# Routed experts: the root of the gate is taken ahead of the square, and its rows come by DMA from a copy in DRAM

## What was changed

The gate moves ahead of the square: relu(u)^2 * cw is computed as (relu(u) * root)^2, with root = cw^0.5. VectorE forms mk = (1 + exp(-logit)) * sum / 2.5 in `lc`, GpSimd raises the whole [128, 256] tile to the power -0.5 (`mhalf` holds -0.5, by which the layer norms also take their roots), and VectorE multiplies by the selection. TensorE transposes the roots in fp32 after the fifth shared unit, ScalarE copies them out of PSUM to [32, 1024], a DMA stores them in DRAM, and one DMA for each expert brings its row of 1024 values back, spread over all 128 partitions (512 KB), into four buffers that lie in parts of `early` and `late` which are no longer needed. The selector matmul goes. In a unit VectorE now does max(u, 0) * root from PSUM in one instruction, ScalarE squares twice from that (a rounded and a full result), and VectorE subtracts. The additions of the shared sums to x for tiles 4 to 7 stand between the first units; the shared expert uses PSUM banks 4 and 5 alone for its up products. GpSimd splits the weights as before.

```diff
+        FF3 = 2 * C1
+
         def cw_landed(n):
 
             return cw_base[n % 4] + 16 * sum(len(cw_rows(m % C1)) for m in range(n % 4, n + 1, 4))
+
+        gates7_dram = nc.dram_tensor("gates7_rows", (E3, TOK), F32, kind="Internal").ap()
+        gF7 = Vc[0:E3, 0:TOK]
+        CW7 = [b_[:, n * TOK:(n + 1) * TOK].rearrange("p (h n) -> p h n", h=2) for b_ in (early, late) for n in range(2)]
+        cw7_base = [cw_landed(FF3 - 4 + n) for n in range(4)]
...
-                    sp.wait_ge(f5["up_lo"], i * 2 + (FF[5] + c - 1))
-                    sp.wait_ge(f5["down_lo"], i * 2 + (FF[5] + c - 1))
-                    sp.dma_start(wring[:, c, 0:2 * W3COLS], w3_in[bass.ds(i * 2 + c, 1)].rearrange("o p n -> (o p) n")
-                                 ).then_inc(f7[f"land{c}"], 16)
+
+            def weights_7(j):
+                sp.wait_ge(f5["up_lo"], FF[5] + j - 1)
+                sp.wait_ge(f5["down_lo"], FF[5] + j - 1)
+                sp.dma_start(wring[:, j % 2, 0:2 * W3COLS], w3_in[j]).then_inc(f7[f"land{j % 2}"], 16)
+
+            def gates_in_7(e):
+                if e >= 4:
+                    sp.wait_ge(f7["act"], 2 * (e - 4) + 2)
+                sp.dma_start(CW7[e % 4], gates7_dram[e:e + 1, :].partition_broadcast(P)).then_inc(cw_land[e % 4], 16)
+
+            sp.wait_ge(f7["gT_ready"], 1)
+            sp.dma_start(gates7_dram, gF7).then_inc(s_stored, 16)
+            sp.wait_ge(s_stored, stored_base + 32)
+            for e in range(4):
+                gates_in_7(e)
+            weights_7(2)
+            for j in range(2, E3 // 2):
+                if j + 1 < E3 // 2:
+                    weights_7(j + 1)
+                gates_in_7(2 * j)
+                gates_in_7(2 * j + 1)
...
             f5, f7 = Fs[5], Fs[7]
+            pool.wait_ge(f7["lread"], 1)
+            pool.tensor_tensor(lc[:, :], lc[:, :], mhalf[:, 0:1].to_broadcast([P, NT * E3]), ALU.pow).then_inc(f7["root"], 1)
             pool.wait_ge(A[6]["pv_full"], NT)
...
             def up_8(n):
-                if n >= 4:
-                    pe.wait_ge(f8["act"], n - 3)
-                up2(ps[:, 4 + n % 4, :], u3[:, n // 2, :, :], n % 2).then_inc(f8["up"], 1)
+                if n >= 2:
+                    pe.wait_ge(f8["act"], n - 1)
+                up2(ps[:, 4 + n % 2, :], u3[:, n // 2, :, :], n % 2).then_inc(f8["up"], 1)
 
             up_8(0)
             up_8(1)
@@ -1032,10 +1053,14 @@
                     up_8(n + 2)
                 pe.wait_ge(f8["h"], n + 1)
                 down_tokens(sbuf_h[:, n % 2, :], n % 2, d3[:, n // 2, :], n < 2).then_inc(f8["down"], 1)
+                if n == 4:
+                    pe.wait_ge(f7["gates"], 1)
+                    for t in range(NT):
+                        ins = pe.transpose(ps[0:E3, 6 + t // 4, (t % 4) * P:(t % 4 + 1) * P],
+                                           ld[:, t * E3:(t + 1) * E3], ident)
+                    ins.then_inc(f7["gT_full"], 1)
             pe.wait_ge(f8["act"], FF[8])
-            gates_T(7, E3)
-            pe.wait_ge(s_sel3, 16)
-            pe.wait_ge(f8["resid"], NT)
+            pe.wait_ge(f7["gT_ready"], 1)
...
                              qT_r[:, xs, half * HALF:(half + 1) * HALF], m == 0, m == 2)
                 ins.then_inc(f7["up"], 1)
-                at_least(f7["h"], n - 1, low - 1)
-                if isinstance(n, int):
-                    chunk = sel3[:, (n // 2) * P:(n // 2 + 1) * P]
-                else:
-                    chunk = sel3[:, bass.ds((n - k) * (P // 2) + (k // 2) * P, P)]
-                mm(ps[:, 2 + k % 2, :], chunk, gT[0:3 * E3, half * HALF:(half + 1) * HALF]).then_inc(f7["cw"], 1)
 
             def down_7(n, low, k, first):
                 c, e, half = k // 4, k // 2 % 2, k % 2
                 if k % 4 == 0:
                     pe.wait_ge(f5["down_lo"], n // 4 + (FF[5] + 1) if isinstance(n, int) else (n - k) // 4 + (FF[5] + c + 1))
                 pe.wait_ge(f5["h_lo"], n + (FF[5] + 1))
+                if first and k == 0:
+                    pe.wait_ge(f8["resid"], 4)
...
-            pe.wait_ge(s_latE, 4)
             for t in range(NT):
-                ins = mm(ps[:, t // 2, (t % 2) * D:(t % 2 + 1) * D], qT[:, 1, tok(t)], L("fc2"), t % 2 == 0, True)
+                if t % 4 == 0:
+                    pe.wait_ge(s_latE, 3 + t // 4)
+                ins = mm(ps[:, 4 + t // 2, (t % 2) * D:(t % 2 + 1) * D], qT[:, 1, tok(t)], L("fc2"), t % 2 == 0, True)
...
-                nc.scalar.activation(sbuf_s[:, n % 2, :], ps[:, 4 + n % 4, :], ACT.Relu).then_inc(f8["act"], 1)
+                nc.scalar.activation(sbuf_s[:, n % 2, :], ps[:, 4 + n % 2, :], ACT.Relu).then_inc(f8["act"], 1)
                 act.wait_ge(f8["act"], n + 1)
                 if n >= 2:
                     act.wait_ge(f8["down"], n - 1)
                 nc.scalar.activation(sbuf_h[:, n % 2, :], sbuf_s[:, n % 2, :], ACT.Square).then_inc(f8["h"], 1)
-            act.wait_ge(f8["h"], FF[8])
-            gates_evac(7, E3)
-
-            def hidden_hi_7(n, k):
-                act.wait_ge(f["h"], n + 1)
-                copy(HH7[:, k, :], H7[0][:, k, :]).then_inc(Fs[5]["h_hi"], 1)
+                if n == 5:
+                    act.wait_ge(f["gT_full"], 1)
+                    copy(gF7.rearrange("p (a n) -> p a n", a=2), ps[0:E3, 6:8, :]).then_inc(f["gT_ready"], 1)
 
             def group_7(base, first):
 
                 for k in range(4):
                     n = base + k
-                    act.wait_ge(f["up"], n + 1)
-                    if not (first and k < 2):
-                        act.wait_ge(f["sq"], n - 1)
-                    nc.scalar.activation(sbuf_s[:, k % 2, :], ps[:, 4 + k, :], ACT.Relu).then_inc(f["act"], 1)
                     act.wait_ge(f["act"], n + 1)
-                    nc.scalar.activation(sbuf_t[:, k % 2, :], sbuf_s[:, k % 2, :], ACT.Square).then_inc(f["sq"], 1)
-                    if not (first and k < 1):
-                        if not first:
-                            act.wait_ge(f["down"], n - 4)
-                        hidden_hi_7(base + (k - 1), (k - 1) % 4)
+                    if not first:
+                        act.wait_ge(f["down"], n - 3)
+                    nc.scalar.activation(HH7[:, k, :], sbuf_t[:, k % 2, :], ACT.Square).then_inc(Fs[5]["h_hi"], 1)
+                    nc.scalar.activation(H7[0][:, k, :], sbuf_t[:, k % 2, :], ACT.Square).then_inc(f["h"], 1)
 
             group_7(0, True)
             with act.Fori(1, FF[7] // 4) as i:
                 group_7(i * 4, False)
-            hidden_hi_7(FF[7] - 1, 3)
-            act.wait_ge(f["down"], FF[7])
             for half in range(2):
+                act.wait_ge(f["down"], FF[7] - 1 + half)
...
-            link(v.tensor_scalar(lb[:, :], lb[:, :], 1.0, None, ALU.add))
+            link(v.tensor_scalar(lb[:, :], lb[:, :], 1.0, 1e37, ALU.add, ALU.min))
...
             link(v.tensor_tensor(rep[:, :], rep[:, :], mk[:, :], ALU.not_equal))
-            link(v.tensor_tensor(lb[:, :], sig[:, :], rep[:, :], ALU.mult))
-            link(v.tensor_reduce(red[:, :], view(lb, E3), AX.X, ALU.add))
-            link(v.reciprocal(red[:, :], red[:, :]))
-            link(v.tensor_scalar(red[:, :], red[:, :], SCALE3, None, ALU.mult))
-            link(v.tensor_tensor(view(ld, E3), view(lb, E3), over(red[:, :], E3), ALU.mult))
-            split(view(ld, E3), E3, f7)
-
-            for t in range(NT):
+            link(v.tensor_tensor(mk[:, :], sig[:, :], rep[:, :], ALU.mult))
+            link(v.tensor_reduce(red[:, :], view(mk, E3), AX.X, ALU.add))
+            link(v.tensor_scalar(red[:, :], red[:, :], 1.0 / SCALE3, None, ALU.mult))
+            v.tensor_tensor(view(mk, E3), view(lb, E3), over(red[:, :], E3), ALU.mult).then_inc(f7["lread"], 1)
+            v.wait_ge(f7["root"], 1)
+            v.tensor_tensor(rep[:, :], rep[:, :], mk[:, :], ALU.mult).then_inc(f7["gates"], 1)
+
+            def shared_residual(t):
 
                 v.wait_ge(f8["down"], FF[8] - 1 + t // 4)
                 residual(7, t, f8["resid"], ps[:, t // 2, (t % 2) * D:(t % 2 + 1) * D], gate(7))
 
             def hidden_lo_7(n, k):
                 v.wait_ge(Fs[5]["h_hi"], n + (FF[5] + 1))
-                v.tensor_tensor(H7[1][:, k, :], H7[0][:, k, :], HH7[:, k, :], ALU.subtract).then_inc(Fs[5]["h_lo"], 1)
-
-            def group_7(base, first):
-
-                for k in range(4):
-                    n = base + k
-                    v.wait_ge(f7["sq"], n + 1)
-                    v.wait_ge(f7["cw"], n + 1)
-                    if not first:
-                        v.wait_ge(f7["down"], n - 3)
-                    v.tensor_tensor(H7[0][:, k, :], sbuf_t[:, k % 2, :], ps[:, 2 + k % 2, :], ALU.mult).then_inc(f7["h"], 1)
+                v.wait_ge(f7["h"], n + 1)
+                v.tensor_tensor(H7[1][:, k % 4, :], H7[0][:, k % 4, :], HH7[:, k % 4, :], ALU.subtract).then_inc(
+                    Fs[5]["h_lo"], 1)
+
+            def group_7(i, first):
+
```

(42 more changed lines are left out.)

## What the kernel has to compute

```python
logits = x @ gate_w.T                      # [1024, 32]
scores = sigmoid(logits)
sb = scores + gate_bias
...                                        # best 2 of 4 groups, then the best 8 of their experts -> topi
wsel = take_along_axis(scores, topi, axis=1)
wsel = wsel / wsel.sum(-1, keepdims=True) * 2.5
cw = zeros((1024, 32)).at[arange(1024)[:, None], topi].add(wsel)
x_lat = x @ fc1_w.T                        # [1024, 128]
h = square(relu(einsum('tl,eil->eti', x_lat, w1)))
h = h * cw.T[:, :, None]                   # the gate of each token and expert
y_lat = einsum('eti,eli->tl', h, w2)
routed = y_lat @ fc2_w.T
shared = square(relu(x @ shared_up_w.T)) @ shared_down_w.T
x = x + tanh(g_ffn[3]) * (shared + routed)
```

## The kernel as it stood

| | |
|---|---|
| median of 3 runs | 892.04 us (891.7 to 894.08) |
| the profiled execution | 888.84 us, its span 886.9 us |
| TensorE busy | 759.0 us (86%) |
| VectorE busy | 585.4 us (66%) |
| ScalarE busy | 434.3 us (49%) |
| GpSimd busy | 329.9 us (37%) |
| the chain that ended last, by engine | PE 46%, DVE 25%, ACT 14%, issue 7%, POOL 6%, DMA 2% |
| 800 to 840 us, in the routed units | PE 40.00, DVE 34.93, ACT 39.24, POOL 17.01 us busy; granted clock 1.00 |

### One profiled run, no edit

One profiled execution on the slowest core, in us unless ns is written; L12 is line 12 of the kernel. 1 busy time (PEld: TensorE's weight loads), 2 busy tenths in 40 slices (PEclk: granted clock), 3 DMA queues, 4 the chain that ended last, 5 costly groups with the idle time before them and its releaser, 6 DMA issues.

```text
span 886.9 us, 15173 instructions
## 1 busy us (share of the span) xinstructions
PE 759.0 (86%) x5416; PEld 579.6 (65%) x5416; DVE 585.4 (66%) x1174; ACT 434.3 (49%) x816; POOL 329.9 (37%) x431
## 2 busy tenths in 40 slices
PE   4987769488889999989999988769764999899996
PEld 3756636356668888778777766548654985566664
DVE  4869432771788886766778646745785436488886
ACT  2453111235345666555554535424337423599995
POOL 5101420252785565724445523445320130034430
PEclk9979769679999999989999979779985559999999
DMA  9600000001445545423333300101000000011101
GB/s 355 206 2 1 1 0 1 1 0 34 131 132 153 174 148 161 136 89 119 120 119 119 95 25 24 37 12 60 1 1 2 5 21 5 1 35 35 47 24 48
DMA packets 24507, 59.51 MB, mean 67 GB/s; under 512 B 3364, under 2 KB 4540, under 8 KB 23836
## 3 DMA queue, kind: packets, MB, share of 16 engines
q1 hardware_dynamic: 24300, 57.61, 20.6%
q0 software_dynamic: 144, 1.05, 0.4%
HBM read 57.50 MB, written 1.15 MB: 66 GB/s over the span
## 4 chain that ended last, share of the span: by engine, by line
PE 46%; DVE 25%; ACT 14%; issue 7%; POOL 6%; DMA 2%; ACTq 1%; DVEq 0%; POOLq 0%
PE ps L571 43%; ACT kpair_r L1088 4%; ACT act_s L1392 3%; DVE x L1498 3%; DVE xn L1420 2%; ACT probs_r L1088 2%; POOL ctx L455 2%; DVE st L1501 2%; DVE hid_h L1721 1%; DVE hid_h_r L1602 1%; POOL probs_r L432 1%; DVE probs L1533 1%; DVE mid_t L1715 1%; DVE vpair L1469 1%; DVE mx L1532 1%
## 5 line engine op out<-in xcount | busy, mean ns | idle before, releaser
L571 PE MATMUL ps<-qT_r,probs_r 128*128 128x512 f32 x768 | 233.3, 407 | 10.8 <-POOL probs_r L432 5.0
L571 PEld LDWEIGHTS ps<-qT_r,probs_r 128*128 128x128 f32 x768 | 145.4, 193 | 45.2 <-POOL probs_r L432 7.3
L432 POOL TENSOR_TENSOR probs_r<-wring,probs_r 128x512 fp32r<-128x512 f32 x72 | 99.1, 1377 | 46.4 <-ACT probs_r L1088 45.4
L571 PE MATMUL ps<-probs_r 128*128 128x512 f32 x288 | 106.3, 410 | 11.5 <-DVE hid_h_r L1602 11.0
L1088 ACT ACTIVATE probs_r<-wring 128x512 fp32r<-128x512 f32 (+1 forms) x128 | 67.7, 530 | 49.5 <-PE ps L571 41.9
L571 PE MATMUL ps<-xn_r,probs_r 128*128 128x512 f32 x288 | 91.5, 400 | 0.0
L410 POOL TENSOR_SCALAR ve<-mv 128x1 f32<-128x1 f32 x64 | 16.0, 250 | 199.8 <-DVE mv L1502 194.8
L1602 DVE TENSOR_TENSOR hid_h_r<-hid_h,probs_r 128x512 fp32r<-128x512 f32 x72 | 58.1, 807 | 41.5 <-ACT probs_r L1088 41.2
L439 POOL TENSOR_TENSOR probs_r<-wring,probs_r 128x256 fp32r<-128x256 f32 x56 | 48.3, 862 | 83.7 <-ACT probs_r L1088 83.0
L571 PEld LDWEIGHTS ps<-probs_r 128*128 128x128 f32 x288 | 55.5, 193 | 30.0 <-DVE hid_h_r L1602 17.8
L1187 ACT ACTIVATE act_s<-ps 128x512 f32<-128x512 f32 x72 | 43.1, 598 | 59.5 <-PE ps L571 58.8
(11 more groups left out here) (260 smaller groups left out, 1450.2 us busy)
## 6 DMA issues: line engine op xcount, KB each, us to landing
wring<-w_dram SPq DMA_DIRECT2D x56, 384.0 KB, 3.2
wring<-w_dram SPq DMA_DIRECT2D x32, 256.0 KB, 2.6
kpair<-gates_rows SPq DMA_DIRECT2D x28, 256.0 KB, 3.5
late<-late_dram SPq DMA_DIRECT2D x1, 5243.0 KB, 28.9
kpair<-gates_rows SPq DMA_DIRECT2D x8, 224.0 KB, 3.4
kpair<-gates_rows SPq DMA_DIRECT2D x8, 192.0 KB, 3.3
rows<-rows_dram SPq DMA_DIRECT2D x1, 1316.5 KB, 13.7
kpair<-gates_rows SPq DMA_DIRECT2D x8, 160.0 KB, 3.4
```

The lines of the kernel that those rows point to most:

```text
L432: pool.tensor_tensor(WL[:, n % 2, 0:W2COLS], wring[:, n % 2, 0:W2COLS], WH[:, n % 2, 0:W2COLS], ALU.subtract).then_inc(Fs[l]["up_lo"], 1)
L571: return pe.matmul(o, lhsT, rhs, start=start, stop=stop, skip_group_check=True)
```

## Expected

The prediction took ScalarE to bound the routed units before, VectorE after, with GpSimd's 40 us power deciding. Start +28.5, additions +2.5, units -6.5, end -0.5 give +24 us: from 892.04 to 916 us, range 903 to 924 us.

## On the chip

The kernel now needs 1.8% more time.

The changed kernel takes 907.6 us (median of 4 runs, 905.42 to 909.09), the kernel before beside it 891.87 us (887.48 to 894.08). The ratio is 1.0181, with a 95% interval from 1.0137 to 1.0225: the change makes the kernel 15.7 us slower.

What follows compares the result with a forecast made beforehand.

Steps and rivals of the forecast that it cites:

- The first unit starts 28 to 29 us later: Start of the routed units: TensorE stops for GpSimd's 40 us power, so the first unit starts near 796 instead of 767.69 us.
- The units give back 6 to 7 us, of which 2.5 us go to the additions: The 64 routed units: 1.57 instead of 1.67 us each, saving 6 to 7 us; additions to x between them cost 2.5 us.
- 0.5 us at the end: End of the kernel, a term of the forecast sum: 0.5 us less.
- The sum: Whole kernel: +28.5 for the start, +2.5 additions, -6.5 units, -0.5 end, +24 us in all, from 892.04 to 916 us.
- The power costs far less per column on a wide tile: GpSimd's power on the gates: 8 us or less, TensorE hardly waits, about 880 us; faster by over 0.3% had chance 0.13.

## Looking back

### Why the prediction was right in its direction, and where its sum was off

**The main cause was named and sized.** The change makes the kernel 15.7 us slower (907.6 against 891.87 us) because GpSimd's power on the [128, 256] gate tile is one instruction of 41.14 us on the path to the first routed unit. With a multiplication of the same shape in its place (0.61 us) the first unit came 33.0 us earlier and the kernel took 870.2 us; with the power on half the columns the instruction took 20.74 us and the kernel 885.2 us. The prediction drew a line through the two small forms in the trace of before, 0.55 us for one column and 1.02 us for four, and got 40 us for 256; over that whole stretch the line holds, with 0.159 us a column between 128 and 256.

**"The first unit starts 28 to 29 us later": confirmed.** Counted from the exponential of the gate it started 67.3 us instead of 36.9 us in, 30.4 us later. The power took 41.14 us where 40 were forecast, and 12.2 us instead of 11 lay between its end and the first unit. The steps behind the power were as told: after a stop of TensorE of 30.40 us the shared work that was left and the trip through DRAM ran side by side, with the clock at its lower level until 796.3 us. What ended last was TensorE's work, not the trip. With the transposes behind all shared work the kernel took 905.7 us, 1.9 us less, and the first unit then waited 7.00 us for the DMA: moving the shared work is worth little while the trip stands.

**"The units give back 6 to 7 us, of which 2.5 us go to the additions": this step failed, in its size.** The units took 93.1 us instead of 108.6 us, with the four additions of the shared sums in them: 15.5 us less where a net 4 us were forecast. The prediction had VectorE set the pace at 1.57 us a unit, by adding the mean times of its two instructions, 0.69 and 0.84 us. Most of the miss lies in that sum. The records of VectorE's instructions that follow each other without a wait overlap: the next starts 0.61 us after one of 0.69 us, which is up to 0.16 us a unit, 10 us in all (an estimate from these two numbers). And the mean of 0.84 us was one of 64 subtractions of which 14 took over 1 us and 14 more 0.86 to 0.93 us, because they started behind a subtraction of GpSimd's; after the change 11 took over 1 us and the mean was 0.78 us. Some 1.6 us lie in the start value: 64 x 1.67 = 107 us were taken for units that had needed 108.6 us. Where GpSimd doesn't hold VectorE up its pair starts anew every 1.33 us, a little less than TensorE's six matmuls, 1.36 us. The stretch from 820 to 880 us ran at 1.41 us a unit.

**The pace of the units now has two limits that lie close together.** Without GpSimd's subtraction of the weights' remainder the units took 90.2 us, and 1.36 us each between 820 and 880 us, TensorE's pace: it was busy for all of these 60 us. With two matmuls instead of three in the up product they took 88.3 us, 1.33 us each in that stretch, TensorE waited for VectorE in 55 of 64, and VectorE 31 times for ScalarE.

**"0.5 us at the end"** was 1.3 us.

**The sum.** 24 us were forecast. The last layer took 13.6 us longer in the traces (30.4 - 15.5 - 1.3), 10.4 us less than forecast: 11.5 us less in the units and 0.8 us less at the end, 1.9 us more at the start. The other 4.5 us between the two profiled executions lie ahead of the exponential. By the medians the forecast of 916 us was 8.4 us too high. That the units' error of 11.5 us was made smaller by 1.9 us too little at the start, and by what came in ahead of the exponential, was luck.

**"The power costs far less per column on a wide tile", the way to a faster kernel,** didn't come true: four columns did say what 256 cost. The time named for that case was about 880 us; with an instruction of 0.61 us in that place (a multiplication, which takes no root) the kernel took 870.2 us, so the rest of the change pays if the roots can be had as cheaply; no run takes them in another way. Taken right after the exponential, beside VectorE's choice of the experts, the same power left the kernel at 896.3 us (ratio to before 1.0036, interval 1.001 to 1.0061): 11.3 us better than the change, and still not faster than the kernel before.

### What to carry to other kernels

Before an instruction is put on a much wider tile, find two widths of it in a trace and draw the line: a start of 0.55 us said nothing here, and the slope of 0.16 us a column everything. Ask when its result is needed: an operation that an engine can hide stands on the path once three engines wait for it in order. For a loop's pace take the distance of starts in a stretch without stalls, not the sum of mean busy times, and work it out for every engine: once ScalarE's pace of 1.67 us was gone, TensorE's (1.36 us) and VectorE's (1.33 us) lay side by side. And look which of two engines starts first where they get in each other's way: 0.03 us decide which of them loses 0.5 us.

### What the runs showed of the hardware

A GpSimd power -0.5 in fp32 on 128 partitions took 0.55, 1.02, 1.65, 20.74 and 41.14 us for 1, 4, 8, 128 and 256 columns; a multiplication took 0.61 us for 256, 67 times less.

VectorE's subtraction of 512 columns with two SBUF operands took 0.69 us alone. Where it started 0.1 us or more before the end of a GpSimd subtraction or multiplication of 256 columns, it ended 0.54 to 0.57 us behind that one's end: 1.23 us when it started 0.07 us behind a subtraction, 0.89 us when it started 0.27 us behind a multiplication. Where it started first, by as little as 0.03 us, it took 0.69 us, and GpSimd's subtraction 1.26 instead of 0.75 us. So what VectorE pays hangs on how long GpSimd's instruction still runs when VectorE's comes.

The power is the exception. While it ran for 41.14 us, VectorE's products of two SBUF operands took 0.43 us, against 0.42 us alone. The Trainium skill, "SBUF — State Buffer", section "SBUF: two separate sides", says that the pair of ports is held for the whole instruction and the other engine fully blocks; beside the power of 41.14 us VectorE was not held, so the trace differs there, and the measurement decides.
